# The dummy matmuls of a recurrence's last block are taken out

## The edit

The last block's calls of `keep_clock` go, and with them the wait for `xw_ready` that stood before the first of them. The calls in the first three steps of block 0 stay.

```diff
@@ -1260,10 +1260,6 @@
                     elif prod and s < STEPS // 2:
                         for m, k in LAYER0_ORDER[2 * s:2 * s + 2]:
                             layer0_product(i + 1, m, k)
-                    if i_is(i, NBLK - 1) and s < STEPS - 1:
-                        if s == 0:
-                            pe.wait_ge(xw_ready, NBLK * FC)
-                        keep_clock()
                     if prod:
                         for m, k in layer1_at.get(s, ()):
                             layer1_product(i + 1, m, k)
```

## The program it belongs to

```python
# x: (32, 512, 512), cond: (32, 512), weights 512 x 512
ys = cond / sqrt(512)
d = rsqrt(einsum('bi,io->bo', ys * ys, W0 * W0) + 1e-8)
x = x + einsum('bsi,io->bso', x * ys[:, None, :], W0) * d[:, None, :]

xw = einsum('ntd,dh->nth', x, Wx) + b
def step(h_prev, xw_t):
    h_next = tanh(xw_t + h_prev @ Wh)
    return h_next, h_next
_, hs = scan(step, cond, swapaxes(xw, 0, 1))
x = x + swapaxes(hs, 0, 1)
```

## Where the time went without the edit

| | |
|---|---|
| time, median of 3 | 1161.93 us |
| the profiled execution's own time | 1162.16 us |
| its span | 1160.3 us |
| TensorE busy (matmuls), share of the span | 1145.7 us, 99% |
| VectorE, ScalarE busy | 1029.5 us, 754.3 us |
| chain that ended last, TensorE's share | 94% |
| last block, first dummy matmul to last recurrent matmul | 1123.79 to 1154.86 us |
| granted clock, 1130 to 1140 and 1140 to 1150 us | 1.00, 1.00 |
| granted clock, 1155 to 1156, 1156 to 1157, 1157 to 1158 us | 1.00, 0.82, 0.50 |

### One profiled run, no edit

One profiled execution on the slowest core, in us unless ns is written; L12 is line 12 of the kernel. 1 busy time (PEld: TensorE's weight loads), 2 busy tenths in 40 slices (PEclk: granted clock), 3 DMA queues, 4 the chain that ended last, 5 costly groups with the idle time before them and its releaser, 6 DMA issues.

```text
span 1160.3 us, 48639 instructions
## 1 busy us (share of the span) xinstructions
PE 1145.7 (99%) x19676; PEld 762.9 (66%) x19676; DVE 1029.5 (89%) x4443; ACT 754.3 (65%) x2861; POOL 597.6 (52%) x502
## 2 busy tenths in 40 slices
PE   8999999999999999999999999999999999999997
PEld 5466666666666666666666666666666666666664
DVE  7989899999888999889999898998998989988887
ACT  6976666666666666666666666666666666666542
POOL 0366555555655556555455555455555555565420
PEclk9999999999999999999999999999999999999999
DMA  9223323123323123323223323223323222311111
GB/s 208 50 57 75 75 58 74 41 56 75 75 57 75 45 51 75 75 57 75 50 46 74 75 57 75 56 46 69 75 57 75 60 48 62 75 26 34 39 39 38
DMA packets 140192, 73.45 MB, mean 63 GB/s; under 512 B 7232, under 2 KB 138432, under 8 KB 139968
## 3 DMA queue, kind: packets, MB, share of 16 engines
q1 hardware_dynamic: 139040, 70.22, 27.3%
q10 hardware_dynamic: 928, 0.13, 0.1%
HBM read 36.77 MB, written 33.55 MB: 61 GB/s over the span
## 4 chain that ended last, share of the span: by engine, by line
PE 94%; ACT 2%; DVE 1%; SPq 1%; DMA 1%; issue 0%; ACTq 0%; DVEq 0%
PE rec_ps L1225 21%; PE mm_ps L1077 18%; PE mm_ps L1079 18%; PE mm_ps L1078 18%; PE rec_ps L1206 18%; DMA x_rows<-in_x_dram 1%; DVE pre_hi L754 1%; ACT h_parts L891 0%; SPq L276 0%; DVE pre L762 0%; SPq L292 0%; PE mm_ps L1162 0%; PE mm_ps L1152 0%; PE mm_ps L1156 0%; SPq L268 0%
## 5 line engine op out<-in xcount | busy, mean ns | idle before, releaser
L891 ACT ACTIVATE h_parts<-pre 128x64 f16<-128x64 f32 x1024 | 253.9, 248 | 388.8 <-DVE pre L762 384.6
L1206 PEld LDWEIGHTS rec_ps<-h_parts,wh_lo 128*128 128x128 f16 x8192 | 279.0, 96 | 128.8 <-ACT h_parts L891 18.0
L754 DVE SCALAR_TENSOR_TENSOR pre_hi<-rec_ps,downs,xw 128x64 f32<-128x64 f32 x1022 | 243.0, 279 | 88.6 <-PE rec_ps L1225 72.6
L1225 PE MATMUL rec_ps<-h_parts,wh_hi 128*128 128x64 f16 x8192 | 321.0, 193 | 0.0
L1206 PE MATMUL rec_ps<-h_parts,wh_lo 128*128 128x32 f16 x8192 | 286.8, 177 | 1.4 <-ACT h_parts L891 0.4
L1225 PEld LDWEIGHTS rec_ps<-h_parts,wh_hi 128*128 128x128 f16 x8192 | 270.1, 97 | 0.0
L771 DVE TENSOR_TENSOR h_parts<-h_ps,h_parts 128x64 f16<-128x64 f32 x1022 | 219.0, 216 | 29.3 <-ACT h_ps L892 5.2
L762 DVE SCALAR_TENSOR_TENSOR pre<-rec_ps,downs,pre_hi 128x64 f32<-128x64 f32 x1022 | 238.4, 275 | 0.0
L338 POOL TENSOR_TENSOR xs<-x_t,ys_unit 128x512 f32<-128x512 f32 x120 | 152.3, 1270 | 147.2 <-ACT x_t L872 147.2
L344 POOL TENSOR_TENSOR xs_lo<-xs,xs_hi 128x512 f16<-128x512 f32 x124 | 143.3, 1157 | 152.5 <-ACT xs_hi L851 152.5
L892 ACT ACTIVATE h_ps<-pre 128x64 f32<-128x64 f32 x1024 | 212.8, 208 | 0.0
(11 more groups left out here) (128 smaller groups left out, 1057.1 us busy)
## 6 DMA issues: line engine op xcount, KB each, us to landing
out_dram<-y_rows SPq DMA_DIRECT2D x252, 128.0 KB, 2.4
x_rows<-in_x_dram SPq DMA_DIRECT2D x124, 256.0 KB, 5.4
x_rows<-in_x_dram SPq DMA_DIRECT2D x8, 128.0 KB, 4.0
w_raw<-in_L_cond_weight_dram SPq DMA_DIRECT2D x8, 128.0 KB, 4.6
wx_raw<-in_L_cond_Wx_dram SPq DMA_DIRECT2D x4, 256.0 KB, 6.9
wh_raw<-in_L_cond_Wh_dram SPq DMA_DIRECT2D x4, 256.0 KB, 9.6
out_dram<-y_rows SPq DMA_DIRECT2D x4, 64.0 KB, 1.7
out_dram<-y_rows SPq DMA_DIRECT2D x6, 32.0 KB, 1.6
```

The costliest lines, as they stand in the source:

```text
L754: v.scalar_tensor_tensor(out=pre_hi[:, HALVES[half]], in0=rec_ps[half][:, :, 0, 0:B], scalar=first_down[:] if i_is(n, 0) else wh_down, in1 ...
L891: a.activation(h_parts[:, HALVES[half], 0, :], pre[:, HALVES[half]], ACT.Tanh).then_inc(h_hi_ready[half], 1)
L1206: mm(rec_ps[half][:, m % 2, 1, 0:B], wh_lo[:, k, cols(m)], h_parts[:, k, 0, :], start=(m % 2 == 0 and k == 0), stop=False, skip_group_chec ...
L1225: last = mm(rec_ps[half][:, m % 2, :, 0:B], wh_hi[:, k, cols(m)], h_parts[:, k, :, :], start=False, stop=(m % 2 == 1 and k == FC - 1), ski ...
```

## On the chip

Change in run time: +0.40%.

The kernel without the last block's dummies takes 1166.93 us (median of 4 runs, 1165.88 to 1168.23) against 1162.07 us (1161.62 to 1162.3) for the kernel before in the same runs: 1.0040 times as long, with a 95% interval of 1.0027 to 1.0052. That is 4.9 us more.

A forecast was written before the change was run, and what follows sets the result against it. The recurrence alone paces the last block, at 2.07 us per step; removing dummies saves next to nothing, but a fallen clock adds 0.5 us over some 12 steps, about 6 us: 1168 us predicted, range 1161.6 to 1173.

The forecast's parts named there:

- The removed work was off the path: Last block: the dummies, 15 times about 1.03 us, are not waited for; removing them saves next to nothing by itself.
- The fall of the clock: Last block without dummies: TensorE works about 1.14 us of each 2.07, so its clock likely falls to 0.50, 1.2 GHz.
- The strongest rival: Last block: recurrent matmuls alone hold full clock, steps stay 2.07 us, kernel 1161.9 us; chance 0.25 for within 0.2%.
- The moment of the fall: Last block: the clock was expected to fall within about 6 us of the block's start.
- The price of a step at half clock: Last block's recurrence: each step at half clock was estimated to grow by 0.5 us.
- The count: Last block: some 12 steps were expected to run at half clock, about 6 us in all.
- two bounds: Growth per last-block step: at least about 0.4 us if only L1225's wider matmuls stretch, at most 1.06 us.
- A return of the clock: Last block: more busy time per step could bring the clock back for part of it; half the loss goes.

## Review

### Why the prediction was right, and which term was off

**The main cause, shown.** The dummies cost no time and keep TensorE's clock. Without them the granted clock fell from 1.00 to 0.50 at 1126.8 us, 5 us into the last block, and did not come back; each later step of the recurrence took 2.40 us instead of 2.07. Twelve such steps at 0.333 us, 0.15 us in the step of the fall and 0.31 us in the last step make 4.46 us of the 4.9 us measured. With the dummies behind every second step only, the clock stayed at 1.00, the steps at 2.07 us, and the kernel took 1162.75 us against 1162.65 of the kernel before: half of the removal cost nothing, because it did not cost the clock. With the dummies behind the first eight steps only, the clock fell 5.7 us after the last of them, the four whole steps behind the fall took 2.40 us, and the kernel took 1164.42 us.

**The removed work was off the path: right.** The forecast read this from the wait of a step's first weight load, which was for ScalarE's state and not for the dummies ahead of it. The first full step without dummies, still at full clock, took 2.07 us as before, and so did the steps without dummies when they alternated with steps that had them.

**The fall of the clock: right, from thin evidence.** The forecast took it from a stretch of the setup in which TensorE was busy 1.71 of 4 us and at whose end the clock fell (0.91 over its second half, then 0.50), and gave it about three chances in four. The clock fell in the last block too, with TensorE's recurrent matmuls alone: the mean granted clock of the whole execution was 0.981 to 0.984 in each of the four timed runs without the dummies, and 0.995 to 0.999 in each of twenty with all of them. The strongest rival, that the recurrent matmuls would hold the clock, fell with it. But the stretch that the forecast rested on tells less than it seemed to. In the same 4 us of the setup (30 to 34 us) TensorE was busy 1.19 to 2.07 us in all five profiled executions; the clock fell there in three of them (busy 1.71, 1.76 and 1.19 us) and held in two (2.07 and 1.55 us). So the forecast's direction was reasoned, and that this one stretch pointed the right way was in part luck. The Trainium skill, page "TensorE: Matmul & The Clock Gate", section "What's actually happening", has the clock depend on how busy the engine has been recently, with two levels, half and full; this trace agrees (1.00 and 0.50, nothing lasting in between).

**The moment of the fall: right.** It was forecast within about 6 us of the block's start; it came 5.1 us after it (1121.74 to about 1126.8).

**The price of a step at half clock: 0.333 us, not 0.5.** This is the term that was mis-sized: the forecast was 12 steps at 0.5 us, 6 us in all, so 1168 us where 1166.93 was measured. The count held: twelve whole steps were slow, and parts of two more. It took an estimate between two bounds, 0.4 us if only the 64-column matmuls of L1225 stretch and 1.06 us if everything does; the measured price is below even the lower one. The chain of waits of the kernel after shows why, in its step at full clock and in one at half clock (start, length, what was on the path):

```profile
1124.03 0.66 PE rec_ps L1206 x16
1124.69 0.37 PE rec_ps L1225 x12
1125.08 0.48 DVE pre_hi L754 x2
...
1135.51 0.69 PE rec_ps L1206 x16
1136.20 0.65 PE rec_ps L1225 x12
1136.88 0.50 DVE pre_hi L754 x2
```

The sixteen matmuls of L1206 with 32 columns went from 0.66 to 0.69 us on the path: they hardly see the clock. Those of L1225 went from 0.37 to 0.65, and only twelve of the sixteen are on the path, because VectorE starts on the first half of the state as soon as that half is summed. With 0.02 more from VectorE's start to the next step (1.03 instead of 1.01) that is 0.33 us. The forecast does not give the working of its 0.4; all sixteen matmuls of L1225 would have grown by 0.37 us at the rate of these twelve (an estimate, 16/12 of 0.28), so it fits all of them on the path. A rule that bears on this is in the Trainium skill, page "TensorE: Matmul & The Clock Gate", section "Wait — 56ns, not 53.3ns?": matmuls follow one another at the time of their columns (53 ns for 64 columns at 1.2 GHz, as an estimate from its N ÷ 1.2 GHz), but never under about 25 ns, however few the columns are. The trace agrees for 64 columns at half clock, 0.65 us for twelve, 54 ns each. For 32 columns the 16 weight loads took 0.56 us at full and 0.58 us at half clock, 35 and 36 ns each, and at full clock the 16 loads of L1225, with twice the columns, took 0.53 us, 33 ns each. So something other than the columns sets the pace there. All three lie above that floor of 25 ns; what it is was not tested.

**A return of the clock: it did not come.** The forecast left room for half of the loss being given back, since slower matmuls keep TensorE busier. It was busy 6.17 of 10 us at half clock and stayed there for some 32 us, to the last matmul (1126.8 to 1158.65).

**What else was removed costs nothing.** The wait for the last layer-1 results went with the dummies. With it put back alone the kernel took 1167.14 us, like the kernel without both (1166.93).

**What stays open.** The medians differ by 4.9 us and the blocks by 4.46; the rest is within the interval of the ratio (1.0027 to 1.0052, that is 3.1 to 6.0 us). The last block began anywhere from 1121.7 to 1123.7 us in the five profiled executions; the fall of the clock at the setup's 30 to 36 us does not order them (the two executions without it began at 1121.7 and 1123.1, the three with it at 1122.5, 1122.5 and 1123.7), and what spreads them was not tested. Why the 32-column matmuls keep their pace at half clock is open too.

### What to carry to other kernels

A busy engine off the critical path can still set the pace, by keeping its own clock: before filler matmuls are taken out, look at what the granted clock did in the stretches of the same trace in which that engine had little work, and in more than one execution, since in the setup here the clock fell in some executions and held in others. Price a fallen clock by the matmuls that stand on the chain, and only those whose columns set their pace: here 12 of 32. Filler can also be thinned: eight of these fifteen groups of dummies kept the clock as well as all of them, and saved no time either, since they were never waited for.

### What the runs showed that was not expected

- The 32-column matmuls with a weight load each took nearly the same time at 1.2 GHz as at 2.4 (0.69 and 0.66 us for sixteen on the chain), those with 64 columns 1.76 times as long (0.65 and 0.37 us for twelve).
- With every second group of dummies gone the clock stayed at 1.00 through the whole last block, with gaps of 1.05 us before the weight loads of every second step.
- The same setup code met a fall of the clock in the profiled execution of the kernel before and none in that of the kernel after (0.50 and 1.00 from 34 to 36 us); it fell there in three of the five profiled executions.
